# Attention-to-experts stretch of a graph-attention and mixture-of-experts layer: another order of work, low weight parts moved from GpSimd to VectorE, another filling order of the raw weight places

## What was changed

- The last hidden columns are copied by ScalarE before the high parts of unit 3, no longer behind them.
- The ELU and residual are computed as the part above zero first (VectorE), then the exponential, then one further VectorE operation for each half.
- Around the norm and the gate VectorE makes the low up parts at other places: unit 1 behind the last combination, 2 while the reciprocal root is computed on GpSimd, 3 behind `Xe_low(1)`, 4 to 7 between the products of pairs 0 and 1. The low down parts 4 to 7 are made by VectorE in pairs 1 and 2; GpSimd makes only the down parts 0 to 3.
- `one_hot` goes ahead of `xn_lows`, and a gather goes through all high parts first; the first one waits for `xn_lo` only before its low parts. `Xe_high(1)` goes ahead of the high parts of unit 7.
- The filler matmuls `keep_running` are fewer.
- The raw places of units 3, 4, 5, ... are 0, 3, 4, 5, 1, 2, 0, ... in place of 0, 1, 3, 4, 2, 0, 1, 5, ...

```diff
@@ -73,8 +73,8 @@
 HR = 3
 LAG = 2
 AHEAD = 8
-RAW_CYCLE = (3, 4, 2, 0, 1, 5)
-RAW_OF = (0, 1, 2, 0, 1) + tuple(RAW_CYCLE[u % RAW] for u in range(UN - 5))
+RAW_CYCLE = (0, 3, 4, 5, 1, 2)
+RAW_OF = (0, 1, 2) + tuple(RAW_CYCLE[u % RAW] for u in range(UN - 3))
 RAW_USE = [RAW_OF[:u + 1].count(RAW_OF[u]) for u in range(UN)]
 RAW_BEFORE = [max((v for v in range(u) if RAW_OF[v] == RAW_OF[u]), default=None) for u in range(UN)]
 
@@ -83,7 +83,9 @@
 PAIRS = UN // UPP
 PPE = UPE // UPP
 SPLIT_AT = {q - (3 if q < PAIRS // 3 else 2): (UPP * q, UPP * q + 1) for q in range(AHEAD // UPP, PAIRS)}
-ON_POOL = (6, 7)
+LOWS_AT = {q - 2: (UPP * q, UPP * q + 1) for q in range(AHEAD // UPP, PAIRS)}
+DN_ON_POOL = 4
+UP_FIRST = 4
 UPR1, DNR1 = 4, 6
 OHT_RING = 3
 EPG = 2
@@ -311,6 +313,7 @@
         proj_ready = sem("proj_ready")
         less_one = sem("less_one")
         ez_ok = sem("ez_ok")
+        above_ok = sem("above_ok")
         x2_ok = sem("x2_ok")
         rs_ok = sem("rs_ok")
         var_ok = sem("var_ok")
@@ -328,7 +331,6 @@
         up_hi_ok = sem("up_hi_ok")
         dn_hi_ok = sem("dn_hi_ok")
         up_lo_ok = sem("up_lo_ok")
-        up_lo_pool = sem("up_lo_pool")
         dn_lo_ok = sem("dn_lo_ok")
         dn_lo_dve = sem("dn_lo_dve")
         up_done = sem("up_done")
@@ -431,18 +433,14 @@
 
         def up_there(eng, u):
 
-            by_pool = sum(v in ON_POOL for v in range(u + 1))
-            if u in ON_POOL:
-                eng.wait_ge(up_lo_pool, by_pool)
-            else:
-                eng.wait_ge(up_lo_ok, u + 1 - by_pool)
+            eng.wait_ge(up_lo_ok, u + 1)
 
         def down_there(eng, u):
 
-            if u < AHEAD:
+            if u < DN_ON_POOL:
                 eng.wait_ge(dn_lo_ok, u + 1)
             else:
-                eng.wait_ge(dn_lo_dve, u + 1 - AHEAD)
+                eng.wait_ge(dn_lo_dve, u + 1 - DN_ON_POOL)
 
         def turned_oh():
 
@@ -680,27 +678,35 @@
                 dve.wait_ge(comb, n + 6)
                 divide(g, a, hs)
 
-            def split_lo(u):
+            def up_low(u):
 
                 dve.wait_ge(up_hi_ok, u + 1)
                 uh, ul, dh, dl = places(u)
                 nc.vector.tensor_tensor(ul, raw_at(u)[:, 0:WUP], uh.bitcast(F32), ALU.subtract).then_inc(up_lo_ok, 1)
-                if u >= AHEAD:
-                    dve.wait_ge(dn_hi_ok, u + 1)
-                    nc.vector.tensor_tensor(dl, raw_at(u)[:, WUP:], dh.bitcast(F32), ALU.subtract).then_inc(dn_lo_dve, 1)
-
-            def x2(k):
+
+            def down_low(u):
+
+                dve.wait_ge(dn_hi_ok, u + 1)
+                uh, ul, dh, dl = places(u)
+                nc.vector.tensor_tensor(dl, raw_at(u)[:, WUP:], dh.bitcast(F32), ALU.subtract).then_inc(dn_lo_dve, 1)
+
+            def x2():
 
                 dve.wait_ge(less_one, 1)
-                dve.wait_ge(ez_ok, k + 1)
-                nc.vector.scalar_tensor_tensor(ez[:, k, :], ez[:, k, :], 1.0, acc[:, k, :], ALU.min, ALU.add).then_inc(x2_ok, 1)
-                dve.wait_ge(x2_ok, 2 * k + 1)
-                nc.vector.scalar_tensor_tensor(acc[:, k, :], bank[2 + k][:], 0.0, ez[:, k, :], ALU.max, ALU.add).then_inc(x2_ok, 1)
+                for k in range(RT):
+                    dve.wait_ge(proj_ready, k + 1)
+                    nc.vector.scalar_tensor_tensor(acc[:, k, :], bank[2 + k][:], 0.0, acc[:, k, :],
+                                                   ALU.max, ALU.add).then_inc(above_ok, 1)
+                for k in range(RT):
+                    dve.wait_ge(ez_ok, k + 1)
+                    dve.wait_ge(above_ok, k + 1)
+                    nc.vector.scalar_tensor_tensor(acc[:, k, :], ez[:, k, :], 1.0, acc[:, k, :],
+                                                   ALU.min, ALU.add).then_inc(x2_ok, 1)
 
             def second_norm():
 
-                dve.wait_ge(x2_ok, 2 * RT)
                 for k in range(RT):
+                    dve.wait_ge(x2_ok, k + 1)
                     nc.vector.bn_stats(bst[:, k, :], acc[:, k, :]).then_inc(xn_ok, 1)
                 for k in range(RT):
                     dve.wait_ge(xn_ok, k + 1)
@@ -709,6 +715,7 @@
                 v, y, t_, r, b = (rs[:, i, :] for i in range(5))
                 dve.wait_ge(xn_ok, n)
                 nc.vector.tensor_scalar(v, mv[:, :, 1], EPS, None, ALU.add).then_inc(var_ok, 1)
+                up_low(2)
                 dve.wait_ge(rs_ok, 1)
                 nc.vector.tensor_tensor(t_, y, y, ALU.mult).then_inc(xn_ok, 1)
                 dve.wait_ge(xn_ok, n + 1)
@@ -850,10 +857,15 @@
             def all_rows():
 
                 X_lows()
+                for u in range(UP_FIRST, AHEAD):
+                    up_low(u)
+                for u in range(DN_ON_POOL, AHEAD):
+                    down_low(u)
                 for u in range(UN):
                     hidden(u)
                     if u + AHEAD < UN:
-                        split_lo(u + AHEAD)
+                        up_low(u + AHEAD)
+                        down_low(u + AHEAD)
                     if u >= UPE and (u - LAG) % UPE == UPE - 1:
                         take_y((u - LAG) // UPE)
                 take_y(E - 1)
@@ -867,14 +879,26 @@
                     if p < PAIRS:
                         if i == PPE - 1 and e + 2 < HALVES:
                             Xe_low(e + 2)
+                        if p == 0:
+                            up_low(4)
                         product(p)
                         if p >= 1:
                             hidden_low(p - 1)
-                        if i == 0 and e % EPG == 0 and e + EPG < E:
+                        if p == 0:
+                            up_low(5)
+                        if p == 1:
+                            up_low(6)
+                            up_low(7)
+                        if i == 1 and e % EPG == 0 and e + EPG < E:
                             one_hot(e + EPG)
                             one_hot(e + EPG + 1)
-                        for u in SPLIT_AT.get(p, ()):
-                            split_lo(u)
+                        for u in LOWS_AT.get(p, ()):
+                            up_low(u)
+                        if p in (1, 2):
+                            for u in ((4, 5), (6, 7))[p - 1]:
+                                down_low(u)
+                        for u in LOWS_AT.get(p, ()):
+                            down_low(u)
                     elif p == PAIRS:
                         hidden_low(p - 1)
                 for t in range(RT):
@@ -937,8 +961,7 @@
                     uv_low(REST[n])
                 if n in MAKE:
                     uv_make(MAKE[n])
-            split_lo(0)
-            split_lo(1)
+            up_low(0)
             for at in range(SLOTS, SLOTS + 8):
                 if at in TAKE_AV:
                     take_av(TAKE_AV[at])
@@ -947,22 +970,19 @@
                         combine(NG - 1, slice(0, HG - 1))
                     take_sums(TAKE[at])
             combine(NG - 1, slice(HG - 1, HG))
-            split_lo(2)
-            split_lo(3)
-            for k in range(RT):
-                x2(k)
+            up_low(1)
+            x2()
             second_norm()
             select()
-            xn_lows()
             take_places()
             one_hot(0)
             one_hot(1)
+            xn_lows()
             make_gates()
             look_for_crowd()
-            split_lo(4)
             Xe_low(0)
-            split_lo(5)
             Xe_low(1)
+            up_low(3)
             is_crowded = dve.value_load(crowded[0:1, 0:1])
             with dve.If(is_crowded == 0):
                 own_rows()
@@ -1012,11 +1032,10 @@
                 if h >= HH + 4 and h < HH + 7:
                     load_w(h - HH - 4)
             load_w(3)
-            load_w(4)
 
             sp.wait_ge(batch_done, SLOTS)
             sp.wait_ge(av_ready, NG * RT)
-            for u in range(5, UN):
+            for u in range(4, UN):
                 if u == RAW_OF.index(5):
                     sp.wait_ge(hid_ok, NG + 1)
                 load_w(u)
@@ -1085,17 +1104,14 @@
             for n in range(UPH - POOL_LEAD, SLOTS):
                 own_block(n)
 
-            def split_lo(u):
+            def down_low(u):
 
                 uh, ul, dh, dl = places(u)
-                if u in ON_POOL:
-                    pool.wait_ge(up_hi_ok, u + 1)
-                    nc.gpsimd.tensor_tensor(ul, raw_at(u)[:, 0:WUP], uh.bitcast(F32), ALU.subtract).then_inc(up_lo_pool, 1)
                 pool.wait_ge(dn_hi_ok, u + 1)
                 nc.gpsimd.tensor_tensor(dl, raw_at(u)[:, WUP:], dh.bitcast(F32), ALU.subtract).then_inc(dn_lo_ok, 1)
 
             for u in range(3):
-                split_lo(u)
+                down_low(u)
 
             pool.wait_ge(hidT_raw, NG)
             nc.gpsimd.iota(place_no[:], pattern=[[1, PLACES]], base=0, channel_multiplier=0,
@@ -1104,13 +1120,9 @@
                                     pattern=[[1, P]], channel_multiplier=-1).then_inc(place_fill, 1)
```

(60 more changed lines are left out.)

## The computation

```python
def _L0_gnn_ref(x, adj, W_seq, a1, a2, W_out, b_out):      # N = 2048, D = 512, H = 16 heads of 32
    seq = (x @ W_seq).reshape(N, H, DH)
    score1 = einsum('nhd,d->hn', seq, a1)
    score2 = einsum('nhd,d->hn', seq, a2)
    scores = leaky_relu(score1[:, :, None] + score2[:, None, :], negative_slope=0.2)
    scores = scores + (1.0 - adj)[None, :, :] * MASK_VAL
    attn = softmax(scores, axis=-1)
    hidden = einsum('hij,jhd->ihd', attn, seq).reshape(N, D_IN)
    return elu(hidden @ W_out + b_out)

def _L0_ffn_ref(x, Wg, W1, W2, W3):                        # E = 8 experts, hidden size 1024, K = 2
    scores = einsum('bsd,ed->bse', x, Wg)
    topk_scores, topk_idx = top_k(scores, K)
    topk_probs = softmax(topk_scores, axis=-1)
    gating = sum(one_hot(topk_idx, E) * topk_probs[..., None], axis=-2)
    hidden = silu(einsum('bsd,ehd->bseh', x, W1)) * einsum('bsd,ehd->bseh', x, W2)
    expert_out = einsum('bseh,edh->bsed', hidden, W3)
    return einsum('bse,bsed->bsd', gating, expert_out)

x = x + _L0_gnn_ref(_layernorm(x), adj, ...)
x = x + _L0_ffn_ref(_layernorm(x)[None], Wg, W1, W2, W3)[0]
return x
```

## The kernel as it stood

| | before |
|---|---|
| time, median of 3 runs | 370.75 us (370.2 to 370.86) |
| the profiled execution's own time | 370.45 us |
| its span on the slowest core | 368.5 us |
| TensorE matmul busy | 341.8 us, 93% |
| VectorE busy | 312.0 us, 85% |
| ScalarE busy | 261.5 us, 71% |
| GpSimd busy | 135.2 us, 37% |
| `up_lo` subtraction on VectorE, 128x1024 | mean 1246 ns, 62 of them |
| `dn_lo` subtraction on VectorE, 128x512 | mean 687 ns, 56 of them |
| matmul of the experts, start to start | 0.23 us |
| TensorE busy in 220 to 360 us of the span | all of it |
| VectorE busy in 260 to 280, 280 to 300, 300 to 320 us | 18.49, 19.32, 18.54 us of 20 |

### Its profile

How to read it: one execution, slowest core, us unless ns; L and a number is a source line. 1 busy time by engine, 2 the same in 40 slices (tenths; PEclk the granted TensorE clock), 3 DMA queues, 4 the chain that set the end, 5 groups by cost and what they waited for, 6 DMA issues and landing times.

```text
span 368.5 us, 6171 instructions; the slowest of 8 cores (364.3 to 368.5 us)
## 1 busy us (share of the span) xinstructions
PE 341.8 (93%) x2158; PEld 282.9 (77%) x2158; DVE 312.0 (85%) x545; ACT 261.5 (71%) x495; POOL 135.2 (37%) x117
## 2 busy tenths in 40 slices
PE   6899999978999979999957789999999999999994
PEld 6897689977898858885634578888888888888882
DVE  2877389998999998898968799969899998989852
ACT  2545257877888899999058387949696978878730
POOL 1251113599998799999320930000000000000000
PEclk9987999988999989998999999999999999999999
DMA  6958100000000005740393499987999999999301
GB/s 151 305 125 49 46 3 0 2 0 16 15 17 29 9 20 136 249 134 0 102 268 144 172 284 339 332 328 235 314 325 311 317 319 329 325 316 327 140 0 64
DMA packets 18134, 60.79 MB, mean 165 GB/s; under 512 B 4257, under 2 KB 6321, under 8 KB 18098
## 3 DMA queue, kind: packets, MB, share of 16 engines
q1 hardware_dynamic: 15986, 59.81, 50.8%
q0 software_dynamic: 2112, 0.52, 2.5%
HBM read 61.36 MB, written 0.54 MB: 168 GB/s over the span
## 4 chain that ended last, share of the span: by engine, by line
PE 57%; DVE 17%; POOL 12%; issue 6%; DMA 5%; ACT 1%; SPq 1%; DVEq 0%; POOLq 0%
PE bank L1334 12%; PE bank L1336 11%; PE bank L1335 11%; POOL mask L1074 10%; DMA xall<-x 4%; PE bank L1394 3%; DVE mask L634 2%; DVE uvr L609 2%; POOL uv L1081 2%; DVE uvf L586 2%; PE bank L1502 2%; DMA w_raw<-ffn_w 2%; DVE oh L797 2%; PE bank L1475 2%; PE bank L1409 2%
## 5 line engine op out<-in xcount | busy, mean ns | idle before, releaser
L1074 POOL TENSOR_SCALAR mask<-s_bc,s_neg 128x256 uint8<-128x256 f32 x64 | 88.9, 1405 | 5.2 <-PE bank L1394 5.2
L687 DVE TENSOR_TENSOR up_lo<-w_raw,up_hi 128x1024 fp32r<-128x1024 f32 x62 | 77.2, 1246 | 5.4 <-ACT up_hi L1155 5.0
L1139 ACT ACTIVATE mask<-s_bc,s_big 128x256 fp8e5<-128x256 f32 x170 | 71.6, 498 | 5.0 <-PE bank L1394 4.9
L1155 ACT CAST up_hi<-w_raw 128x1024 fp32r<-128x1024 f32 x64 | 67.8, 1059 | 7.7 <-DMA w_raw<-ffn_w 4.0
L1394 PE MATMUL bank<-uv,mask 128*128 128x198 bf16 x512 | 56.1, 256 | 6.2 <-DVE mask L634 3.6
L1394 PEld LDWEIGHTS bank<-uv,mask 128*128 128x128 fp8e5 x512 | 46.5, 100 | 18.3 <-issue 5.8
L1334 PE MATMUL bank<-up_hi,Xe_hi 128*128 128x512 f32 x128 | 50.9, 398 | 2.1 <-DVE Xe_lo L804 2.1
L1336 PE MATMUL bank<-up_hi,Xe_lo 128*128 128x512 f32 x128 | 50.4, 394 | 0.0
L1335 PE MATMUL bank<-up_lo,Xe_hi 128*128 128x512 f32 x128 | 50.2, 392 | 0.0
L1156 ACT CAST dn_hi<-w_raw 128x512 fp32r<-128x512 f32 x64 | 40.1, 627 | 0.0
L690 DVE TENSOR_TENSOR dn_lo<-w_raw,dn_hi 128x512 fp32r<-128x512 f32 x56 | 38.5, 687 | 0.0
(11 more groups left out here) (205 smaller groups left out, 685.7 us busy)
## 6 DMA issues: line engine op xcount, KB each, us to landing
w_raw<-ffn_w SPq DMA_DIRECT2D x64, 768.0 KB, 7.1
xall<-x SPq DMA_DIRECT2D x4, 512.0 KB, 8.0
xall<-x SPq DMA_DIRECT2D x2, 1024.0 KB, 17.0
s_bc<-s_rows SPq DMA_DIRECT2D x16, 128.0 KB, 3.0
w_seqT<-W_seqT SPq DMA_DIRECT2D x1, 1024.0 KB, 12.6
w_out<-W_out SPq DMA_DIRECT2D x1, 1024.0 KB
adj<-adjT POOLq DMA_DIRECT2D x4, 128.0 KB, 7.9
acc<-x SPq DMA_DIRECT2D x1, 512.0 KB
```

Of the source, the lines that this page charges most:

```text
L687: nc.vector.tensor_tensor(ul, raw_at(u)[:, 0:WUP], uh.bitcast(F32), ALU.subtract).then_inc(up_lo_ok, 1)
L1074: nc.gpsimd.tensor_scalar(mask[:, n % RING, k, :].bitcast(U8), s1_bc[:, h % S1_RING, :], s2_neg[:, BJ * b + k, h:h + 1], float(ONE8), ALU. ...
L1139: last = nc.scalar.activation(mask[:, n % RING, k, :], s1_bc[:, h % S1_RING, :], ACT.Relu, scale=BIG, bias=s2_big[:, BJ * b + k, h:h + 1], ...
L1155: nc.scalar.copy(uh, raw_at(u)[:, 0:WUP]).then_inc(up_hi_ok, 1)
```

## Measured

The kernel needs nearly the same time, 0.43% more.

The changed kernel takes 371.98 us in the median of 20 runs, the kernel before 370.16 us in 20 runs of the same session. The ratio is 1.0043, 95% interval 1.0027 to 1.0059: slower by 0.43%, 1.6 us. (The medians are over all 20 runs of each kernel, while the ratio and the 1.6 us leave out the few that ran in a slower state.) Faster by 2.4 us was forecast.

A forecast was written before the change was run, and what follows sets the result against it. TensorE, busy from 220 to 360 us, was taken as the bound, so only an earlier experts' start counts. About 5.2 us gained, less 2 to 3.5 us of stalls, left some 2.4: 368.3 us, range 365.9 to 370.9.

The forecast's parts named there:

- What bounds the kernel: TensorE is busy from 220 to 360 us, so only an earlier experts' start without new gaps moves the end.
- The serial head: Around the last hidden columns: copy first 2.2 us, one low part fewer 0.5, shorter ELU 0.5, cost 0.4; together 2.8.
- first term: ScalarE copies the last hidden columns ahead of the high parts that waited for a load: about 2.2 us gained.
- The entry into the experts: First pair's second half waits less for Xe_lo, 1.5 us gained; one-hots' 5.33 us slowness and TensorE's 0.94 us wait go.
- What is given back: Around pairs 2 to 5: unit 10's load lands 5 to 7 us later, TensorE stalls 2 to 3.5 us.
- The forecast's own other side: Late loads and VectorE 93 to 97% busy hand on stalls: 7 us of stalls, 372.5 us; slower had chance 0.14.

## Review

### Why the prediction was wrong

**The main cause.** The changed kernel is 0.43% slower because VectorE makes the low down parts of weight units 4 and 5 only at the end of pair 1, although it is idle for 1.45 us before. The raw place of unit 4 comes free with that subtraction, so the load of unit 10 starts at 214.8 us, 9.6 us behind the load ahead of it (slowest core). In the kernel before, both loads were issued together, at 205.6 us. TensorE loses 5.65 us between the pairs 1 and 5 (24.39 us against 18.74, medians of eight cores), and the 3.4 us gained before that are spent. Two runs show it from both sides. With the same four subtractions made by the same engine one pair earlier, the changed kernel was 1.0% faster than before (366.7 against 370.8 us), where the whole change is 0.4% slower. With nothing but such late subtractions put into the old kernel (all four in pair 1) it took 376.3 us.

**What bounds the kernel: right.** The forecast said that only an earlier start of the experts without new gaps behind it moves the end. From pair 5 to the last matmul the kernel before and the changed one both take 130 us.

**The serial head: right direction, first term too large.** The forecast took 2.2 us from copying the last hidden columns ahead of a high part that waited for a load. That wait was read on the slowest core, core 7, where the projection started 3.2 us behind the transposition; the eight cores show 0.9 to 3.2 and 1.6 in the median, against 0.9 on each core afterwards. That is 0.7 us. The copy moved alone in the old kernel brought pair 1 forward by 0.7 us and was worth 1.2 us of the time (ratio 0.9966, 0.9945 to 0.9986).

**The entry into the experts: the waits went, the gain was smaller.** The one-hots fell from 5.33 to 1.11 us, and the second half of the first pair no longer waited. Pair 1 was reached 2.5 us earlier, counted from the last hidden transposition, where the sum had 4.7 us (5.2 less the half microsecond ahead of that point); the copy explains 1.5 of the difference of 2.2. The clock is worth about one more, so it covers the rest: on the slowest core the granted clock was 0.76 in 200 to 210 us, and the first six matmuls of the first pair began some 0.43 us apart, the later ones 0.23, which are the two levels 1.2 and 2.4 GHz. TensorE had stood idle for 2.7 us ahead of the expert counts. Two variants of the changed kernel, one with ScalarE's high parts one pair later and one with the low down parts one pair earlier, are nearly the same code up to pair 1 and reached it about 1 us sooner. The first of them shows the same idle stretch of 2.7 us, so why the low level lasted longer in the changed kernel is not shown.

**What is given back: the failed step.** The forecast named this chain, engine by engine (the late low down part of unit 4, the late load of unit 10, ScalarE in line behind it, TensorE behind ScalarE), and the place of the load (near 213 us; it was 214.8). But it priced the whole at 2 to 3.5 us of stalls, and it was 5.65. The waits of TensorE alone were 3.5 us in the median of the eight cores (2.1 to 4.0), against none before, so they lie at the upper end of that price. Some 2 us came on top, for which the forecast had no term. What the runs show of both:

- ScalarE works in a fixed order, and the wait for unit 10 stood in it ahead of the rows gathered for the next experts, the silu of pair 3 and the rounded hidden values of pair 2. It waited 6.81 us, and on that core TensorE then stopped for 3.5. With the high parts made one pair later, 2.1 of the 5.65 us went, and the time fell to 368.75 us (ratio 0.9942).
- The other 3.6 us stayed in that run, of which 2.1 in the median were waits of TensorE, for the low parts of the late units. In the changed kernel the DMA engines had been 36% busy between 210 and 220 us, against 96% in the kernel before; from 220 to 240 us, with the units late, they were 95% busy and more and moved 302 and 328 GB/s. A unit (768 KB, or 786 thousand bytes) at 330 GB/s takes 2.38 us, and TensorE uses one in 2.39 us from pair 5 on, so the queue hardly catches up by itself: TensorE's waiting brings the two back into step. The Trainium skill, HBM Reference, section Specifications (TRN2), gives about 358 GB/s as a core's share when both cores of a pair stream; the trace is in line with it, with 313 to 345 GB/s in the stretches of 10 us from 260 to 340 us and DMA engines 95% busy and more.
- Behind the stop the clock was low: 0.83 in 220 to 230 us, and the down matmuls that followed began 0.43 us apart. Between the pairs 1 and 5 the granted clock was 0.87 to 0.93 on all eight cores, against 1.00 before. What that costs can be read in the run with the later high parts, where four cores kept 1.00 there: less its waits, this stretch took them 19.4 us, and the four cores with 0.93 to 0.94 took 20.7 to 21.0. So the low clock is worth about 1.3 to 1.6 us; the 0.6 us by which even the full clock's 19.4 exceeds the 18.75 of before stay open.

With 5.65 in place of the forecast's 2.75 or so, and a gain of 3.4 (2.5 and 0.9 ahead of the transposition) in place of 5.2, the sum is 2.2 us slower; measured were 1.6. The loss alone decides the sign: against the forecast gain of 5.2 it still leaves the kernel slower, while with the forecast loss the measured gain would have made it 0.65 us faster. The forecast's own other side, stalls of 7 us and 372.5 us, is close to the time that came, but partly by luck, since both its stalls and its gain were too large. Its mechanism, stalls handed on from pair to pair by a VectorE with too much to do, is not what happened: the loss ended by pair 5, and from there to the last matmul nothing was lost.

**Fewer fillers are not the cause.** With the old number of filler matmuls the changed kernel took 372.8 us, a ratio of 1.0050 to before. TensorE reached pair 1 by 1.1 us sooner and then took 1.6 us longer to pair 5.

**Nor is it the amount of work on VectorE.** In the fastest kernel, at 366.7 us, VectorE made the same low parts as in the changed one, and only the low down parts 4 to 7 stood one pair earlier.

**What stays open.** Whether the new order of the raw places is worth anything by itself was not tried. It does not make the stall: with it kept and the low down parts 4 to 7 on GpSimd, pair 1 to pair 5 took 18.9 us, as before, and the stall came in the old order too, once these parts were late. In both orders unit 10 can't start before the low parts of unit 4: in the old one because it stands in line behind unit 9, in the new one because it takes that unit's place.

### What to carry to other kernels

An operation that frees a buffer for a load deserves its place by what the load feeds, not by when its own result is read: here subtractions of 0.7 us each, the first of which TensorE wants only some 8 us later, were worth 5 us when four of them moved by one pair. When work moves from an idle engine to a busy one, list each buffer that it frees and follow the next load through every in-order queue that will wait for it, then price the stall as the whole chain and not as its last link, and add what TensorE loses at the low clock behind it. And read a wait that depends on a DMA on all cores before it goes into a sum, since the slowest core may be the one that has it worst.

### What the runs showed of the hardware

With the low down parts 4 to 7 back on GpSimd, a VectorE operation on two elements a partition, with two inputs, took 1.2 us beside a GpSimd subtraction and 0.16 us alone. With two such operations in the chain the expert counts came 2.1 us later than in the changed kernel. So a helper engine's "free" time beside a serial chain of tiny operations is not free. The Trainium skill, SBUF — State Buffer, section SBUF: two separate sides, says that VectorE operations with two inputs in SBUF contend with a GpSimd operation that reads SBUF, and that the one which comes first holds the shared ports for its whole length; by that rule a tiny operation can wait for as long as a subtraction takes, and the trace agrees, since one subtraction took 1.24 us and each of the two operations 1.2.
